# One-hot rows of the rest keys fetched tap by tap beside the main rows, with shorter position arithmetic and a new order of pieces

### What does this kernel compute?

```python
x = x + tanh(g_xattn[0]) * cross_attention(layernorm(x), ctx)        # 16 heads of 8
x = x + tanh(g_ffn[0]) * moe(layernorm(x))                           # 8 experts, top 2, and a shared one
x = x + tanh(g_xattn[1]) * deformable(ctx, ctx, layernorm(x))        # below
x = x + tanh(g_ffn[1]) * (x @ W[idx] + b[idx])                       # idx = argmax(log_softmax(logits) + gumbel(u))

def deformable(k, v, q):                                             # 16 heads, NK = 5 taps
    K, V, Qp = k @ Wk.T + bk, v @ Wv.T + bv, q @ Wq.T + bq
    off = Qp @ Woff.T + boff                                         # one offset per query, head, tap
    loc_x = mod(ref + off + loc, sign_lens)
    ix = ((loc_x / (key_len - 1) * 2 - 1 + 1) * key_len - 1) / 2
    x0 = floor(ix); dx = ix - x0
    sk = 0.5 * ((1 - dx) * gather0(K, x0) + dx * gather0(K, x0 + 1)) # rows outside count as zero
    sv = 0.5 * ((1 - dx) * gather0(V, x0) + dx * gather0(V, x0 + 1))
    attn = softmax(Qh @ sk / sqrt(8)) over the taps
    return concat(attn @ sv) @ Wo.T + bo
```

### What was edited?

The separate one-hot array of the rest keys (OHR) is gone: each tap's array OH holds 16 main and 4 rest planes, and one comparison per tap (O) makes both; Ot is dropped. For this the rest positions are shifted per quarter of the partitions (C_SHIFT), stored in another order and fetched in two groups (taps 0 and 1, taps 2 to 4), eight issues per block where there were four. The position arithmetic rounds once and adds one wrap term in place of two corrections, and the sign is folded into weights ahead of time. All nine splits run on VectorE. ORDER is new: Z pieces rise from 5 to 15, most of them in groups, G3s.0 and G3d.0 now come ahead of G2c.1, and O.0.0 to O.0.2 come ahead of G0d.1.

```diff
-POOL_SPLITS = (5, 8)
-
-
-C_ID, C_K0, C_KR, C_LOC, C_REF, C_RANK, C_TAIL, C_VALID, C_SQ, C_SK, C_SEL, C_FIRST, C_KM, C_BQK, C_N = (
-    0, 128, 129, 130, 132, 212, 220, 221, 222, 223, 224, 240, 241, 243, 251)
+REST = (slice(0, 2), slice(2, NK))
+REST_WHEN = (0, 2)
+POOL_SPLITS = ()
+
+
+C_ID, C_K0, C_LOC, C_REF, C_RANK, C_TAIL, C_VALID, C_SQ, C_SK, C_SEL, C_FIRST, C_KM, C_BQK, C_SHIFT, C_N = (
+    0, 128, 130, 132, 212, 220, 221, 222, 223, 224, 240, 241, 243, 251, 331)
...
-    A0s.0 Qx.0 A0a.0 A0b.0 Kx.0 A0s.1 K.0-1 Sh.0 Rw.0 Sh.1 A1.0.0 W0.0 A1.0.1-3 Sh.2 P.0 A1.0.4 Z.0 A1.0.5 A2.0
-    A0a.1 Sl.3 A3.0.4 A0b.1 Sl.1 Sl.6 A3.0.0-1 V.0 Sl.0 A3.0.2-3 A1.1.0-1 A4.0 B.0 A1.1.2-3 A4t.0 A1.1.4-5 A5a.0
-    Sl.5 Z.1 A2.1 Yw.0 Sl.2 A5b.0 A3.1.4 A3.1.0-2 F0s.0 F0a.0 Sl.7 A3.1.3 F0b.0 A4.1 Sl.4 F0c.0 A4t.1 U.0.0 A5a.1
-    F0g.0 U.0.1-2 A5b.1 D.0.0-1 F0s.1 F0h.0 U.0.3 Sl.8 D.0.2 Y.0 D.0.3 F0d.0 F0a.1 R.0.0 U.0.4 R.0.1 F0b.1 U.0.5
-    R.0.2-3 F0c.1 F0e.0 D.0.4 U.0.6-7 N.0 F0g.1 D.0.5 U.0.8 D.0.6 Rb.0 R.0.4 Z.2 U.1.0 D.0.7 R.0.5-6 U.1.1 R.0.7
-    D.0.8 L.0 R.0.8 F2.0 G0s.0 U.1.2-3 Nb.0 D.1.0-1 F0h.1 G0a.0 U.1.4 G0c.0 R.1.0 D.1.2 U.1.5 F0d.1 R.1.1-2 U.1.6
-    D.1.3 F0e.1 G0d.0 U.1.7 T.0 R.1.3 D.1.4 T.1 D.1.5 U.1.8 Rb.1 D.1.6-8 R.1.4-8 F2.1 G0b.0 G0s.1 G0a.1 G0c.1 G0d.1
-    Ot.0 O.0.2 O.0.0 Z.3 G0b.1 O.0.1 Z.4 G1.0.0-2 O.0.4 Pk.0.0 O.0.3 G1.0.3 Pk.0.1 G1.0.4 Pk.0.2-4 G2a.0 O.1.0 Ot.1
-    G2b.0 G1.1.0 O.1.1-2 G2c.0 G1.1.1 G3a.0 Pk.1.0 O.1.3 G1.1.2 Pk.1.1 O.1.4 G1.1.3 Pk.1.2 G1.1.4 Pk.1.3-4 G2a.1
-    G3b.0 G2b.1 G2c.1 G3s.0 G3c.0 G3a.1 G3d.0 G3b.1 G3s.1 G3c.1 G3d.1
+    Qx.0 A0s.0 A0a.0 A0b.0 Kx.0 K.0 A0s.1 K.1 A1.0.0-1 Sh.0-1 P.0 Rw.0 A0a.1 W0.0 Sh.2 A1.0.2-5 Z.0 A2.0 A0b.1
+    A3.0.4 Sl.5 A3.0.0 Sl.3 Sl.7 V.0 A3.0.1-2 Sl.2 A3.0.3 Sl.8 B.0 Sl.0 A4.0 A1.1.0-1 A4t.0 A1.1.2-3 A5a.0 A1.1.4-5
+    A5b.0 Z.1-3 A2.1 Z.4 A3.1.4 F0s.0 Sl.1 A3.1.0 F0a.0 Sl.4 Yw.0 Sl.6 A3.1.1-2 F0b.0 A3.1.3 U.0.0 L.0 F0c.0 A4.1
+    U.0.1 A4t.1 F0g.0 D.0.0 A5a.1 U.0.2 A5b.1 U.0.3 F0s.1 F0h.0 D.0.1-2 U.0.4 Y.0 R.0.0 D.0.3 F0d.0 R.0.1-2 U.0.5-6
+    F0e.0 D.0.4 F0a.1 U.0.7 N.0 U.0.8 D.0.5-6 R.0.3 F0b.1 U.1.0 Rb.0 F0c.1 R.0.4 D.0.7-8 R.0.5-7 Nb.0 U.1.1-2 D.1.0
+    U.1.3 R.0.8 F2.0 F0g.1 G0a.0 G0s.0 D.1.1 F0h.1 U.1.4 G0c.0 U.1.5 D.1.2 F0d.1 D.1.3 F0e.1 G0d.0 U.1.6 R.1.0-2 T.0
+    D.1.4 R.1.3 U.1.7 T.1 D.1.5 U.1.8 Rb.1 R.1.4 D.1.6 R.1.5 D.1.7 R.1.6-7 D.1.8 R.1.8 F2.1 G0b.0 G0s.1 G0a.1 G0c.1
+    O.0.0-2 G0d.1 Z.5 O.0.3-4 G0b.1 G1.0.0-4 Pk.0.0-2 Z.6-8 Pk.0.3-4 G2a.0 O.1.0-1 G2b.0 G2c.0 Z.9-10 G1.1.0-1 Z.11
+    G3a.0 O.1.2 Z.12 G1.1.2 Pk.1.0 O.1.3 Pk.1.1-2 O.1.4 G3b.0 G1.1.3-4 G3s.0 Pk.1.3-4 G2a.1 G3c.0 G3d.0 Z.13 G2b.1
+    G2c.1 G3a.1 G3b.1 G3s.1 G3c.1 Z.14 G3d.1
...
-        lens = sb("lens", [128, 4])
+        lens = sb("lens", [128, 5])
...
-        rstds = sb("rstds", [128, NB, 1])
...
-        OHM = sb("OHM", [128, NB, NK, H, T], F16)
-        OHR = sb("OHR", [128, NB, NQ, NK, T], F16)
-        JBM, JBR = OHM[:].bitcast(BF16), OHR[:].bitcast(BF16)
+        OH = sb("OH", [128, NB, NK, H + NQ, T], F16)
+        JB = OH[:].bitcast(BF16)
...
-                        sp.dma_start(JBM[:, b, n].rearrange("p h s -> p (h s)"), dj[b, 0, n * H:(n + 1) * H].rearrange("h s -> (h s)")
+                        sp.dma_start(JB[:, b, n, 0:H].rearrange("p h s -> p (h s)"), dj[b, 0, n * H:(n + 1) * H].rearrange("h s -> (h s)")
                                      .partition_broadcast(128)).then_inc(jb_in[b][n], 16)
-                        if n == 0:
+                        for c, taps in enumerate(REST):
+                            if n != REST_WHEN[c]:
+                                continue
                             for j in range(NQ):
-                                sp.dma_start(JBR[32 * j:32 * j + 32, b].rearrange("p q n s -> p (q n s)"),
-                                             dj[b, 1, j * UNQ:(j + 1) * UNQ].rearrange("x s -> (x s)")
-                                             .partition_broadcast(32)).then_inc(jbr_in[b], 16)
+                                own = dj[b, 1].rearrange("(j n q) s -> j n (q s)", j=NQ, n=NK)[j, taps]
+                                sp.dma_start(JB[32 * j:32 * j + 32, b, taps, H:].rearrange("p n q s -> p n (q s)"),
+                                             own.partition_broadcast(32)).then_inc(jbr_in[b][c], 16)
...
                     pe.wait_ge(oh_ready, oh_at["O", b, n] + 1)
-                    pe.wait_ge(oht_ready, b + 1)
                     o = take_ring(piece).rearrange("p (h c) -> p h c", h=H)
                     for h in range(H):
                         for part in range(2):
-                            pe.matmul(o[:, h], OHM[:, b, n, h], TAB[:, 0, part, h, :], start=((h, part) == (0, 0)), stop=False)
+                            pe.matmul(o[:, h], OH[:, b, n, h], TAB[:, 0, part, h, :], start=((h, part) == (0, 0)), stop=False)
                     for quad in range(NQ):
                         for part in range(2):
-                            last = pe.matmul(o[:, quad * NQ:(quad + 1) * NQ], OHR[:, b, quad, n],
+                            last = pe.matmul(o[:, quad * NQ:(quad + 1) * NQ], OH[:, b, n, H + quad],
                                              TAB[:, 1, part, quad * NQ:(quad + 1) * NQ, :],
...
                 elif kind == "Y":
                     dve.wait_ge(misc_ready, m + 1)
-                    dve.tensor_copy(Woff2[:], MISC[:, 0:HN])
+                    dve.tensor_scalar(Woff2[:], MISC[:, 0:HN], sgn[:], None, ALU.mult)
                     dve.tensor_copy(WqT, MISC[:, 256:384])
                     step(dve.tensor_tensor(boffr[:], MISC[:, 128:128 + HN], boffr[:], ALU.add))
                     dve.nop().then_inc(off_ready, 1)
                     dve.nop().then_inc(misc_free, 1)
+                    for blk in range(NB):
+                        last = dve.tensor_scalar(offb[:, blk], boffr[:], cst[:, C_LOC + blk:C_LOC + blk + 1], sgn[:], ALU.add, ALU.mult)
+                    step(last)
...
-                    dve.tensor_scalar(lens[:, 3:4], sgn[:], S2 / (S2 - 1.0), None, ALU.mult)
-                    for blk in range(NB):
-                        last = dve.tensor_scalar(offb[:, blk], boffr[:], cst[:, C_LOC + blk:C_LOC + blk + 1], sgn[:], ALU.add, ALU.mult)
-                    step(last)
+                    step(dve.tensor_scalar(lens[:, 3:4], sgn[:], S2 / (S2 - 1.0), None, ALU.mult))
+                    step(dve.tensor_tensor(lens[:, 4:5], lens[:, 0:1], lens[:, 3:4], ALU.mult))
...
                 elif kind == "G0c":
 
                     p = [pos[:, i] for i in range(6)]
-                    size, less, per, back = (lens[:, i:i + 1] for i in range(4))
+                    less, per, back, wrap = (lens[:, i:i + 1] for i in range(1, 5))
                     dve.wait_ge(rstd_ready, stat_at["G0s", b] + 1)
-                    step(dve.tensor_scalar(rstds[:, b], rstd[:, b], sgn[:], None, ALU.mult))
                     dve.wait_ge(misc_ready, m + 1)
-                    step(dve.scalar_tensor_tensor(out=p[0], in0=MISC[:, 0:HN], scalar=rstds[:, b], in1=offb[:, b],
+                    step(dve.scalar_tensor_tensor(out=p[0], in0=MISC[:, 0:HN], scalar=rstd[:, b], in1=offb[:, b],
                                                   op0=ALU.mult, op1=ALU.add))
                     dve.nop().then_inc(misc_free, 1)
-                    step(dve.tensor_scalar(p[1], p[0], per, -0.5, ALU.mult, ALU.add))
-                    step(dve.tensor_scalar(p[1], p[1], MAGIC, -MAGIC, ALU.add, ALU.add))
-                    step(dve.scalar_tensor_tensor(out=p[2], in0=p[1], scalar=less, in1=p[0], op0=ALU.mult, op1=ALU.add))
-                    step(dve.scalar_tensor_tensor(out=p[1], in0=p[2], scalar=size, in1=p[1], op0=ALU.is_ge, op1=ALU.add))
-                    step(dve.scalar_tensor_tensor(out=p[1], in0=p[2], scalar=0.0, in1=p[1], op0=ALU.is_lt, op1=ALU.subtract))
-                    step(dve.scalar_tensor_tensor(out=p[0], in0=p[1], scalar=size, in1=p[0], op0=ALU.mult, op1=ALU.add))
-                    step(dve.tensor_scalar(p[2], p[0], back, -0.5, ALU.mult, ALU.add))
-                    step(dve.tensor_scalar(p[3], p[2], -0.5, MAGIC, ALU.add, ALU.add))
+                    step(dve.tensor_scalar(p[1], p[0], per, MAGIC, ALU.mult, ALU.add))
+                    step(dve.tensor_scalar(p[1], p[1], -MAGIC, less, ALU.add, ALU.mult))
+                    step(dve.tensor_tensor(p[0], p[1], p[0], ALU.add))
+                    step(dve.tensor_scalar(p[1], p[0], 0.0, wrap, ALU.is_lt, ALU.mult))
+                    step(dve.scalar_tensor_tensor(out=p[2], in0=p[0], scalar=back, in1=p[1], op0=ALU.mult, op1=ALU.add))
+                    step(dve.tensor_scalar(p[3], p[2], -1.0, MAGIC, ALU.add, ALU.add))
                     dve.tensor_scalar(p[1], p[3], -MAGIC, 1.0, ALU.add, ALU.add)
-                    dve.tensor_scalar(p[5].rearrange("p (j q n) -> p n q j", n=NK, q=NQ),
-                                      p[3].rearrange("p (n q j) -> p n q j", n=NK, q=NQ), -MAGIC, 1.0,
```

(24 more changed lines are left out.)

### What did one profiled run look like?

How to read it: one execution, slowest core, us unless ns; L and a number is a source line. 1 busy time by engine, 2 the same in 40 slices (tenths; PEclk the granted TensorE clock), 3 DMA queues, 4 the chain that set the end, 5 groups by cost and what they waited for, 6 DMA issues and landing times.

```text
span 135.1 us, 3237 instructions; the slowest of 8 cores (127.9 to 135.1 us)
## 1 busy us (share of the span) xinstructions
PE 104.1 (77%) x1217; PEld 82.9 (61%) x1222; DVE 91.8 (68%) x292; ACT 59.6 (44%) x156; POOL 32.2 (24%) x52
## 2 busy tenths in 40 slices
PE   6789473999769979989999999831994409995760
PEld 2285241877347868879999988721593409992340
DVE  4727976077882338668979865768975099977941
ACT  3129983872205477386776764510223231142010
POOL 6487032800001041909712000050300000001021
PEclk9999959599965899999999999965579755799997
DMA  4989999800000000000000004999389950000000
GB/s 88 168 199 338 325 300 278 218 0 0 5 0 0 7 0 0 0 5 0 0 7 0 0 17 70 150 289 338 137 178 228 349 228 2 5 0 0 5 19 19
DMA packets 10386, 13.42 MB, mean 99 GB/s; under 512 B 889, under 2 KB 7553, under 8 KB 10370
## 3 DMA queue, kind: packets, MB, share of 16 engines
q1 hardware_dynamic: 9954, 13.01, 36.1%
q10 hardware_dynamic: 416, 0.20, 0.5%
HBM read 12.99 MB, written 0.21 MB: 98 GB/s over the span
## 4 chain that ended last, share of the span: by engine, by line
PE 53%; DVE 28%; issue 8%; ACT 5%; DMA 2%; POOL 1%; POOLq 0%; DVEq 0%; ACTq 0%
PE DOWN L848 9%; PE UP L838 8%; PE RING L884 4%; DVE OHM L1229 3%; PE RING L887 3%; DVE nmax L1125 2%; PE SUM L738 2%; PE RING L771 2%; DMA cst<-in_consts 2%; PE RING L776 2%; PE RING L774 2%; PE MISC L636 2%; PE RING L753 2%; DVE KM L1026 2%; PE MISC L631 2%
## 5 line engine op out<-in xcount | busy, mean ns | idle before, releaser
L550 ACT ACTIVATE hT<-UP,M 128x128 f32<-128x128 f32 x72 | 20.2, 377 | 6.5 <-PE UP L838 6.5
L848 PE MATMUL DOWN<-W,hT 128*128 128x128 f32 x144 | 19.2, 280 | 0.3 <-ACT hT L550 0.3
L848 PEld LDWEIGHTS DOWN<-W,hT 128*128 128x128 f32 x144 | 17.4, 192 | 0.8 <-ACT hT L550 0.5
L884 PE MATMUL RING<-TAB,OHM 128*128 128x32 f16 x320 | 10.0, 181 | 7.3 <-DVE OHM L1229 4.5
L838 PE MATMUL UP<-xnTf,W 128*128 128x128 f16 x216 | 14.6, 219 | 0.3 <-ACT hT L550 0.3
L884 PEld LDWEIGHTS RING<-TAB,OHM 128*128 128x128 f16 x320 | 9.3, 99 | 8.9 <-DVE OHM L1229 5.7
L838 PEld LDWEIGHTS UP<-xnTf,W 128*128 128x128 f16 x216 | 13.1, 98 | 1.0 <-issue 0.6
L642 PE MATMUL UP<-idle_rows 128*128 128x512 bf16 x32 | 10.6, 466 | 2.9 <-DVE sc L1252 1.4
L360 POOL TENSOR_TENSOR rstd<-ve,mhalf 128x1 f32<-128x1 f32 x8 | 4.4, 554 | 27.5 <-DVE ve L933 27.3
L1239 DVE TENSOR_TENSOR prod<-RING,Qx 128x256 f32<-128x256 f32 x10 | 4.2, 422 | 6.7 <-ACT GV L585 5.8
L509 ACT ACTIVATE PT<-RING 128x512 f32<-128x512 f32 x10 | 6.0, 597 | 5.3 <-PE RING L776 2.7
(11 more groups left out here) (276 smaller groups left out, 231.7 us busy)
## 6 DMA issues: line engine op xcount, KB each, us to landing
OHM<-scratch_positions SPq DMA_DIRECT2D x10, 512.0 KB, 9.9
w1f<-in_w SPq DMA_DIRECT2D x3, 768.0 KB, 9.9
W<-in_w SPq DMA_DIRECT2D x3, 768.0 KB, 15.1
OHR<-scratch_positions SPq DMA_DIRECT2D x8, 160.0 KB, 7.5
M<-in_mats SPq DMA_DIRECT2D x1, 591.5 KB, 13.6
W<-in_w SPq DMA_DIRECT2D x1, 512.0 KB
keys_in<-in_keys SPq DMA_DIRECT2D x1, 145.0 KB, 3.8
X<-in_x ACTq DMA_DIRECT2D x1, 128.0 KB, 3.4
```

Source lines behind the costliest of these rows:

```text
L550: last = act.activation(hT[:, i % HSLOTS, chunk], UP[:, i % 2, chunk], ACT.Silu, scale=1.0 / W1SCALE, bias=b1c[:, piece[2] * NC + c:piece[ ...
L848: last = pe.matmul(o, hT[:, i % HSLOTS, c * T:(c + 1) * T], W2[:, e, c, :], start=(c == 0), stop=(c == NC - 1))
L884: pe.matmul(o[:, h], OHM[:, b, n, h], TAB[:, 0, part, h, :], start=((h, part) == (0, 0)), stop=False)
```

### How long did it take before?

| | before |
|---|---|
| measured, median of 3 | 135.63 us (134.79 to 136.09) |
| the profiled execution | 136.85 us |
| its span on the slowest core (core 4) | 135.1 us |
| TensorE busy | 104.1 us, 77% of the span |
| VectorE busy | 91.8 us, 68% |
| ScalarE busy | 59.6 us, 44% |
| GpSimd busy | 32.2 us, 24% |
| chain that ended last | TensorE 53%, VectorE 28%, issue 8%, ScalarE 5% |

### What happened to the run time?

The kernel now needs 4.8% less time.

The changed kernel takes 129.12 us (median of 4, 128.39 to 129.81), the kernel before 135.77 us beside it (134.79 to 136.09): ratio 0.9521, 95% interval 0.9448 to 0.9593, or 6.65 us less. The profiled execution after took 128.39 us, its spans by core are 123.9 to 126.6 us. Beside the experiments the kernel before took 133.1 to 134.1 us in one group and 133.9 to 135.7 us in the other, counting its undisturbed runs alone, to which the ratios there refer; its profiled execution (136.85 us) lies above the times given here.

A forecast was written before the change was run, and what follows sets the result against it. TensorE at a low clock was taken to bound the first attention's second block, VectorE's stream the gather. Terms of 1.5, 0.6, 0.5 and 1.0 us sum to 3.6 us: 135.6 - 3.6 = 132.0 us, range 129.3 to 135.2 us.

The forecast's parts named there:

- The attention products at half clock: Second block of first attention: TensorE's 7.00 us at clock 0.59 shrink towards 4.1 us if fillers hold it; 1.5 us counted.
- The step that failed: Expert layers between attention and gather: the prediction names no term for them.
- The wait taken to stay: Gather: 2.51 us in which TensorE waits for nothing shown stay, as its stream there is nearly unchanged.
- Shorter position arithmetic: Ahead of the second block's fetch: position chain loses two dependent steps of 0.30 us, 0.6 us gained.
- The first gather product: Start of the gather: this product no longer has to wait for Ot; 0.5 us counted.
- the comparisons cost VectorE as much as before: Gather, VectorE: Ot's 0.89 us leaves, five O grow from 0.74 to 0.89 us; 0.1 us per block, nothing in sum.
- The end: End of the chain: G3d.0 ahead of G2c.1 stops holding the shared bank before block 1's product; 1.0 us gained.
- The rival: Gather: ten added fillers and 1 KB rest-row pieces delay it by 4 us, clock low: 137.5 us; slower 0.11.

The follow-up runs named there:

- another kernel with the old order: The changed kernel with the old order of pieces, L.0 moved behind U.0.0 and two splits back on GpSimd: 138.77 us, ratio 1.0411.

### Why the direction was right and the size too small

The prediction counted 3.6 us; 6.65 us were measured.

**The main cause is the new order, not the fetch or the arithmetic.** The kernel before with the new order alone took 130.1 us, 1.0 us more than the changed kernel; its ratio to the kernel before is 0.9765 (0.9693 to 0.9838), that of the whole change 0.9521 (0.9448 to 0.9593). All nine splits moved to VectorE with it, which was not tried alone. Fetch and arithmetic alone, with the sign's pieces left where the old order has them, took 134.2 us, a ratio of 0.9945 whose interval (0.9873 to 1.0016) reaches to no change. The kernel before differed by some 2 us between these comparisons, so the stages of one execution are the better account: by the sum of their medians over the cores the order alone gives 4.2 us, fetch and arithmetic alone 0.9 us, and both together 6.4 us before rounding, so that 1.3 us come only where both are in. The largest part is between A2.1, just ahead of block 1's attention products, and the last down product of the expert layers: 48.6 us before, 44.2 us after, 45.2 us with the order alone and 48.6 us with fetch and arithmetic alone.

**The attention products at half clock: mechanism right, term too small.** The prediction saw TensorE busy for 7 us at a granted clock of 0.59 and counted 1.5 us, half of what the full clock would give, for holding it with added filler products. The products now run at 1.00, and the time from A2.1 to the last exponential fell by 1.8 us as the median of the cores, from 7.44 to 5.66 us. On the slowest core, from whose rows the term was read, it fell by 2.8 us (8.47 to 5.66), nearly the whole; but before the change only three cores had 0.60 throughout, and one had 1.00. That one took 5.96 us, so 0.3 us of the fall are not the clock. How many cores keep it without the fillers differs from execution to execution: another kernel with the old order had 1.00 on five. With the three fillers there taken out again, three of eight cores fell back by 1.3 us. The Trainium skill, "TensorE: Matmul & The Clock Gate", section "Part 1: The HAM clock gate", has a full and a half rate that follow how busy TensorE has lately been; by that rule a fuller stretch ahead of the products keeps the rate. The trace agrees: TensorE worked 1.22 of the 3 us up to 39 us before and 2.40 of 3 us after, and the four profiled kernels with these fillers have 1.00 on every core, the four without them on 13 of 32 cores.

**The step that failed: the expert layers were given no term.** The prediction named the attention and the gather as the places where the change acts, and put the expert layers between them at nothing, without a reason. Before, TensorE idles 2.55 us between A2.1 and the last down product, in waits of 0.1 to 0.6 us for VectorE's softmax of the router, for ScalarE's copies and the like. Two of them in TensorE's timeline before (core 4):

```profile
48.52 0.63 PE L806 MATMUL MISC<-cst,OT 128*128 128x128 f32 x4 [0.61 <-DVE gt L1155]
...
57.81 0.30 PE L631 MATMUL MISC<-cst,xn 128*128 128x128 f32 x1 [0.45 <-ACT w9T L448]
```

The new order puts products of the expert layers in front of these waits; 0.43 us are left. Some 0.4 us of the difference are only covered by the filler behind A2.1: without it the idle time is 0.80 us, and five cores took the same time there. Behind the last exponential the stage fell from 41.1 to 38.5 us, by 2.6 us, and its idle time from 1.95 to 0.43 us. With the old order put back from A2.1 to F2.1 alone, and all fillers kept, the stage grew by 2.3 us on every core (44.2 to 46.4) and the kernel took 130.9 us. Of the 2.3 us, 1.6 us are idle time (2.04 less 0.43); what the rest is stays open.

**The wait taken to stay went away.** The prediction left 2.51 us in the gather, in which TensorE waits for nothing that the profile shows, as they were. This step failed too: after the change no core has such a gap between gather products, and from the first gather product to G2a.0, block 0's scores, the median fell from 11.0 to 9.5 us, on the slowest core from 11.9 to 9.5. With the new order alone the stage took 9.4 us, with fetch and arithmetic alone 8.9 us, where one core kept a gap of 0.48 us: either one was nearly enough. The gap stands at one place in TensorE's stream, as told below, so what moves the stream against the transfers can move it. Only one execution of the kernel before was profiled (136.85 us), so how large the gap is in its faster ones is not known.

**Shorter position arithmetic: right for block 1, overlooked for block 0.** 0.6 us were counted ahead of block 1's fetch; with the new order in both, the stage that holds block 1's chain is 6.7 us with the long form and 5.9 us with the short one. The same steps for block 0 were given no term. With the new order and the long form they show: TensorE waited 0.95 us for block 0's positions in the expert layers, and with the short form that wait is gone.

**The first gather product: half a microsecond was counted for the rest comparison (Ot) leaving its path.** The time from G0d.1 to that product fell by 0.9 us, but with Ot put back under the new order it still fell by 0.7. So the order gave most of it: O.0.0 comes first, and of two fillers ahead of the product one is left; which of the two it is was not tried. That the comparisons cost VectorE as much as before was right: 4.54 us for block 0's five against 0.89 + 5 x 0.74 = 4.59 us for the six of before.

**The end: right.** G3d.0, block 0's last product, ahead of G2c.1 was to give 1.0 us; the stage from G2a.1 to the end fell from 10.2 to 9.2 us, and every kernel with the new gather order has 9.2.

**A loss that was not foreseen.** From the first query sum to A2.1 the kernel is 2.0 us slower, with the new order alone as well. 1.1 us of it lie before the first maximum, where the statistics of block 1 (0.6 us) now stand on VectorE between the two halves of K. What the other 0.9 us are was not tried; it is not the fillers ahead of A2.1, without which the stage takes 28.2 us.

**The rival.** Fillers in TensorE's order and smaller pieces of the rest rows were to delay the gather. Without the fillers there the kernel took 129.7 us, and the time from A2.1 to the end is the same 85.2 us, so the fillers delay nothing that shows. The rest rows do land late: in the old order VectorE waited up to 2.2 us for them on six of eight cores, and from G2a.0 to G2a.1 that kernel took 15.8 us instead of 14.2. The new order hides this (14.4 us), since other work stands in front.

By stages, as medians over the cores, the sum is: 1.95 us lost at the front and 0.24 from G2a.0 to G2a.1; 4.40, 0.85, 0.86, 1.50 and 1.02 gained in the expert stage, the stage of block 1's position chain, the way to the first gather product, block 0's gather and the end. That is 6.44 us, against 6.65 us measured and 3.6 us forecast. Two gains that were put at nothing (2.6 us behind block 1's attention products, 1.5 us in block 0's gather) and terms that were too small outweigh the 2.2 us lost, which were not counted either; the sum would have been further off without that loss.

### What carries over to other kernels?

In a stage that looks full by its busy share, list the gaps of the engine one by one, and sum them: 1.5 us of short gaps closed in the 41 us behind the attention products are more than either the 0.85 or the 0.95 us that the shorter arithmetic gave, and another order of the pieces closes them. A new piece of set-up work is priced by where it stands: the same few small steps on VectorE cost 4.5 us in one place of the old order (138.8 against 134.2 us). An order and a transfer belong together: the rest rows landed up to 2.2 us late in the old order and the new one hid it.

### What was not expected of the hardware?

The gap in the gather is tied to a place in TensorE's stream. On all eight cores of the kernel before it stands between the fifth and the sixth product of the last tap of block 0, and lasts 0.47 to 2.95 us, while block 1's fetch keeps the DMA engines busy (share 0.99 from 103 to 108 us on core 4). TensorE's timeline before, core 4:

```profile
102.59 0.28 PE L884 MATMUL RING<-TAB,OHM 128*128 128x32 f16 x5
105.38 0.84 PE L884 MATMUL RING<-TAB,OHM 128*128 128x32 f16 x27 [2.51 <-issue]
```

After the change it stands ahead of a filler, where it costs little (core 2 of after):

```profile
105.63 0.60 PE L655 MATMUL SUM<-idle_rows 128*128 128x512 bf16 x2 [0.97 <-issue]
106.07 1.05 PE L896 MATMUL MISC<-cst,GA 128*128 128x128 f32 x8
```

With the three fillers around A2.1 removed, six products fewer ahead of it, it came five products later, on the one core that shows it, behind the two fillers and three products of G3a.0:

```profile
107.89 0.59 PE L655 MATMUL SUM<-idle_rows 128*128 128x512 bf16 x2
108.33 0.50 PE L896 MATMUL MISC<-cst,GA 128*128 128x128 f32 x3
109.27 0.72 PE L896 MATMUL MISC<-cst,GA 128*128 128x128 f32 x5 [0.45 <-issue]
```

That speaks for TensorE waiting for its next block of instructions, which comes by the same DMA engines; the page of after lists such transfers, 0.16 MB in 10 packets, or 16 KB each:

```profile
q8 instruction: 10, 0.16, 0.6%
```

The trace has the time of each packet, and it fits. On all eight cores of the kernel before one of these packets ends 1.4 to 1.6 us before the gap does: on core 4 it takes from 102.63 to 103.92 us, and TensorE goes on at 105.38 us. The same holds on the three cores of after that show the gap (1.4 to 1.5 us) and on the one without the three fillers (1.4 us). On the four cores of the kernel before with the longest gaps (2.5 to 2.95 us) the packet starts within 0.3 us of the gap's start, so it came late. What made it late was not tried by a run of its own. The Trainium skill, "Runtime: NRT & Kernel Launch", section "Instruction fetch mechanics", says that each engine's sequencer refills its instruction memory in blocks of 16 KiB over a DMA queue of its own, and that this is mostly hidden. The size agrees with the page. Up to 2.95 us were not hidden here, if the gap is such a wait, as the packets' times say.
